# Cross attention with its stacks built on chip: two-part Q and K products in row bands, with mask, decay and maxima on the tensor engine

### What does this kernel compute?

```python
# first (L = 0)
scores = einsum('bhqd,bhkd->bhqk', qh, kh) * DH ** -0.5
attn = softmax(where(arange(Lkv)[None, :] <= arange(Lq)[:, None], scores, -inf), axis=-1)
x = x + einsum('bhqk,bhkd->bhqd', attn, vh) @ Wo.T + bo
# second (L = 1)
scores = einsum('bhqd,bhkd->bhqk', Q, K) / sqrt(8)
scores = scores - time_decay * abs(pos[:, None] - pos[None, :])
x = x + einsum('bhqk,bhkd->bhqd', softmax(scores, axis=-1), V) @ wo + bo
```

### Which lines change?

Both phases become one, `cross`. Q and K are split into two float32r parts; for each group of 512 tokens, 32 DMAs on the chip copy the parts from one SBUF tile into stacks for all eight batches at once, in which a head takes 32 rows (four products of parts times eight), and four heads lie in the four bands of 32 partitions. The maxima go through a transpose and one ScalarE copy into `MT`; a product with a constant table (`SEL`) subtracts them, and in the second attention adds the decay outside the diagonal blocks; the mask or the decay of the diagonal blocks is a product for the maxima's scores too, so VectorE only reduces. The maxima run 22 heads ahead. All values are spread into a table for eight batches in the preparation. A step computes two heads, and two heads' scores for maxima; each kind rotates over three PSUM banks.

```diff
-            QS = cut(4 * H * S, BF16)
-            KS = cut(4 * H * S, BF16)
+            QS = own("QS", B * 4 * S, F32R)
+            KS = own("KS", B * 4 * S, F32R)
...
-                sp.dma_start(scratch[L][2 * g + b].rearrange("k a r t -> r (k a) t"),
-                             parts[:, :, :, b * S:(b + 1) * S].rearrange("p k a t -> p (k a) t"))\
-                    .then_inc(stored(L, g), 16)
...
+                        if g >= 2:
+                            dve.wait_ge(n_(f"stack{g - 2}_loaded"), STACKED)
+                        dve.tensor_copy(parts[u][:, 0].bitcast(F32R), qk[u]).then_inc(n_("hi"), 1)
+                        dve.wait_ge(n_("hi"), g + 1)
+                        dve.tensor_tensor(parts[u][:, 1], qk[u], parts[u][:, 0], ALU.subtract)\
+                            .then_inc(n_("lo"), 1)
...
+                    def stack(g):
+                        p = parts[g % 2]
+                        for dst, k, halves in ((QS, 0, (0, 0, 1, 1)), (KS, 1, (0, 1, 0, 1))):
+                            for i in range(4):
+                                for c in range(4):
+                                    r = 32 * i + DH * c
+                                    sp.dma_start(dst[r:r + DH, :].bitcast(F32).rearrange("d (g c) -> d g c", g=4)
+                                                 [:, :, 2 * g * S:(2 * g + 2) * S],
+                                                 p[32 * i:32 * i + 32, halves[c], k, :])\
+                                        .then_inc(n_(f"stack{g}_loaded"), 16)
...
-            def pe_max_scores(pe, b, pos):
-                wait(pe, "max", 16 * b + pos - 1)
-                for t in range(2):
-                    last = pe.matmul(PS[:, pos % 2, t * S:t * S + KEYS[t]],
-                                     QS[0:MROW, bass.ds(slot(b) + pos * S + t * P, P)],
-                                     KS[0:MROW, bass.ds(slot(b) + pos * S, KEYS[t])], start=True, stop=True)
...
+                    def score(h, t):
+                        b, g, r = place(h)
+                        q0 = P * t if causal else 0
+                        pe.matmul(PS[:, 3 + slot(h) % 3, t * S:t * S + S - q0],
+                                  KS[r:r + 32, bass.ds(stack_col(b, g) + t * P, P)],
+                                  QS[r:r + 32, bass.ds(stack_col(b, g) + q0, S - q0)],
+                                  start=(t == 0), stop=True, skip_group_check=True)
+                    def less_max(h, t):
+                        b, g, r = place(h)
+                        q0 = P * t if causal else 0
+                        k = g if causal else g * KT + t
+                        pe.matmul(PS[:, 3 + slot(h) % 3, t * S:t * S + S - q0],
+                                  SEL[r:r + 32, k * P:(k + 1) * P],
+                                  MT[r:r + 32, (b % 2) * S + q0:(b % 2 + 1) * S],
+                                  start=False, stop=True, skip_group_check=True)
...
+                    def decay_q(a, t):
+                        r = place(a)[2]
+                        pe.matmul(PS[:, a % 3, S * t:S * t + S], EQ[r:r + 32, t * P:(t + 1) * P],
+                                  SEL[r:r + 32, 0:S], start=False, stop=True, skip_group_check=True)
+                    def bias(bk, transposed):
+                        if causal:
+                            pair = (identb[:, :], MASK) if transposed else (MASK, identb[:, :])
+                            return pe.matmul(diagonal(bk), pair[0], over(pair[1], 2), start=False, stop=True,
+                                             skip_group_check=True)
+                        for a in range(2):
+                            last = pe.matmul(diagonal(bk), DEC[:, a * P:(a + 1) * P], over(DIST[:, :], 2),
+                                             start=False, stop=True, skip_group_check=True)
+                        return last
+                    def step(heads, ahead):
+                        if heads:
+                            wait(pe, "exp", slot(heads[1]) - 2)
+                            if heads[0] % H == 0:
+                                pe.wait_ge(n_("exp"), max_slot(heads[0] // H) + 1)
+                        if ahead:
+                            wait(pe, "max", ahead[1] - 2)
+                        for t in range(2):
+                            for h in heads:
+                                score(h, t)
+                            for a in ahead:
+                                score_q(a, t)
+                        for t in range(2):
+                            for h in heads:
+                                less_max(h, t)
+                            if not causal:
+                                for a in ahead:
+                                    decay_q(a, t)
+                        for a in ahead:
+                            bias(a % 3, False).then_inc(n_("A"), 1)
+                        for h in heads:
+                            bias(3 + slot(h) % 3, True).then_inc(n_("S"), 1)
+                    def maxima(b):
+                        pe.wait_ge(n_("mp"), b + 1)
+                        wait(pe, "exp", max_slot(b) - 2)
+                        for t in range(2):
+                            last = pe.transpose(PS[:, 3 + max_slot(b) % 3, t * P:(t + 1) * P],
+                                                MX[:, t].rearrange("p i r -> p (i r)"), ident[:, :])
+                        last.then_inc(n_("S"), 1)
...
-                    for t in range(2):
-                        last = dve.tensor_tensor_reduce(junk[:, 2 * (pos % 4) + t, 0:KEYS[t]],
-                                                        PS[:, pos % 2, t * S:t * S + KEYS[t]],
-                                                        bias[:, t, 0:KEYS[t]], 1.0, LOW, ALU.add, ALU.max,
-                                                        M[:, t, pos:pos + 1])
...
+                        dve.wait_ge(n_("A"), a + 1)
+                        dve.tensor_reduce(M[b % 2][:, :, pos_],
+                                          PS[:, a % 3, 0:NCOL].rearrange("p (x c) -> p x c", x=NBLK), AX_X,
+                                          ALU.max).then_inc(n_("max"), 1)
...
-                act.activation(PT[:, n % 4, :, 0:NCOL], PS[:, 2 + 2 * (n % 2):4 + 2 * (n % 2), 0:NCOL], ACT.Exp)\
-                    .then_inc(sem(z + "exp"), 1)
+                        act.activation(PT[:, h % 8, 0:NCOL], PS[:, 3 + slot(h) % 3, 0:NCOL], ACT.Exp)\
+                            .then_inc(n_("exp"), 1)
...
-            for a in range(3):
-                    sp.dma_start(QS[MROW + a:MROW + a + 1, bass.ds(slot(b) + f * 8 * S, 8 * S)]
-                                 .rearrange("o (h t) -> o h t", h=8),
-                                 mT[8 * a:8 * a + 8, f, :]).then_inc(sem(z + f"mrow{f}"), 16)
+                        act.activation(MT[:, (b % 2) * S:(b % 2 + 1) * S], PS[:, 3 + max_slot(b) % 3, 0:S],
+                                       ACT.Copy).then_inc(n_("exp"), 1)
...
+                    for a in range(0, LEAD, 2):
+                        if a % (2 * H) == 0:
+                            pe.wait_ge(n_(f"stack{a // (2 * H)}_loaded"), STACKED)
+                        step((), (a, a + 1))
+                    maxima(0)
+                    for n in range(NH // 2):
+                        b, m = divmod(n, 8)
+                        a = 2 * n + LEAD
+                        ahead = (a, a + 1) if a < NH else ()
+                        if ahead and a % (2 * H) == 0:
+                            pe.wait_ge(n_(f"stack{a // (2 * H)}_loaded"), STACKED)
+                        if m == 7 and b + 1 < B:
+                            maxima(b + 1)
+                        step((2 * n, 2 * n + 1), ahead)
+                        if b:
+                            if m == 3:
+                                tail1(b - 1)
+                            if m == 5:
+                                tail2(b - 1)
+                            if m == 7:
+                                tail3(b - 1)
+                        if n % 2 and n >= 3:
+                            values((n - 3) // 2)
```

More of the change, by code:

```diff
@@ L12 @@
 I32 = mybir.dt.int32
+F32R = mybir.dt.float32r
 P = 128
@@ L82, in phase @@
         def phase(run, *args):
-            result = run(*args)
+            with ExitStack() as cx:
+                run(cx, *args)
             own = [n for n in sems if not n.endswith(("_loaded", "_stored", "_stats"))]
@@ L571, in spread_values @@
[L571 to L587, removed]
@@ L606, in slot, with cross, own @@
[L606 to L613, removed]
+        STACKED = 16 * 32
+        LEAD = 22
+        NH = B * H
+        VBALL = VA[:, :].rearrange("p (b t h c) -> p b t h c", b=B, t=KTILE, h=H)
+        def cross(cx, L, stats):
+            causal = L == 0
+            z = f"y{L}_"
+            n_ = lambda s: sem(z + s)
+            KT = 1 if causal else KTILE
+            NCOL = 3 * P if causal else 2 * S
+            DIAG = slice(0, 3, 2) if causal else slice(0, 4, 3)
```

(232 more changed lines are left out.)

541 lines of the change are left out of this document (227 added, 314 removed).

### What did one profiled run look like?

One profiled execution on the slowest core, in us unless ns is written; L12 is line 12 of the kernel. 1 busy time (PEld: TensorE's weight loads), 2 busy tenths in 40 slices (PEclk: granted clock), 3 DMA queues, 4 the chain that ended last, 5 costly groups with the idle time before them and its releaser, 6 DMA issues. The chain is left out here.

```text
span 1167.5 us, 16396 instructions
## 1 busy us (share of the span) xinstructions
PE 830.0 (71%) x5238; PEld 511.0 (44%) x5238; DVE 599.7 (51%) x2123; ACT 375.3 (32%) x591; POOL 197.7 (17%) x321
## 2 busy tenths in 40 slices
PE   4657422655696966874831367788955999999998
PEld 3535301534564643542621045666735444444443
DVE  4544841444564875996293444565645233333333
ACT  3232401322355642002322023343533233333333
POOL 3331600010013125533070000000121000000000
PEclk9859755887796787996966588898975999999999
DMA  4000132111100000000014311110000000000001
GB/s 160 1 1 19 48 121 85 60 58 49 43 4 1 1 1 0 1 0 1 2 40 111 111 72 48 44 47 39 3 2 10 9 14 18 18 19 13 18 18 45
DMA packets 32683, 39.49 MB, mean 34 GB/s; under 512 B 2778, under 2 KB 27994, under 8 KB 30310
## 3 DMA queue, kind: packets, MB, share of 16 engines
q1 hardware_dynamic: 32614, 38.62, 9.9%
HBM read 29.89 MB, written 7.34 MB: 32 GB/s over the span
## 5 line engine op out<-in xcount | busy, mean ns | idle before, releaser
L963 DVE CUSTOM_DVE_ANT_0 AR<-PS,AR 128x256 bf16<-128x256 f32 (+1 forms) x512 | 174.3, 388 | 214.8 <-PE PS L860 212.8
L875 PE MATMUL PS<-AR 128*128 128x256 bf16 (+1 forms) x512 | 128.6, 279 | 114.3 <-DMA AR<-AR 114.3
L1021 ACT ACTIVATE AR<-PS 128x768 f32<-128x768 f32 (+1 forms) x128 | 117.1, 917 | 248.0 <-PE PS L880 247.6
L1781 DVE TENSOR_TENSOR AR<-PS,AR 128x512 f32<-128x512 f32 x128 | 88.5, 692 | 160.3 <-ACT AR L1753 160.3
L860 PE MATMUL PS<-AR 96*128 96x256 bf16 (+1 forms) x512 | 104.9, 293 | 52.4 <-DMA AR<-parts 48.0
L1753 ACT ACTIVATE AR<-PS 128x512 f32<-128x512 f32 (+1 forms) x132 | 78.8, 597 | 180.9 <-PE PS L1810 172.0
L1793 PE MATMUL PS<-AR 128*128 128x512 f32 x256 | 130.9, 591 | 0.5 <-DVE AR L1781 0.5
L1810 PE MATMUL PS<-AR 128*128 128x512 f32 x256 | 130.8, 592 | 0.0
L875 PEld LDWEIGHTS PS<-AR 128*128 128x128 bf16 x512 | 53.0, 104 | 138.0 <-issue 121.8
L880 PE MATMUL PS<-AR 128*128 128x128 bf16 x768 | 83.7, 230 | 0.0
L1810 PEld LDWEIGHTS PS<-AR 128*128 128x128 f32 x256 | 47.9, 188 | 62.3 <-issue 61.5
(11 more groups left out here) (261 smaller groups left out, 1289.8 us busy)
## 6 DMA issues: line engine op xcount, KB each, us to landing
AR<-parts SPq DMA_DIRECT2D x48, 192.0 KB
AR<-parts SPq DMA_DIRECT2D x16, 576.0 KB
parts<-AR SPq DMA_DIRECT2D x16, 384.0 KB, 10.2
VA<-in_ctxT SPq DMA_DIRECT2D x8, 256.0 KB, 2.6
AR<-in_wup SPq DMA_DIRECT2D x32, 64.0 KB, 1.9
AR<-in_wdown SPq DMA_DIRECT2D x32, 64.0 KB, 1.9
W<-in_wts SPq DMA_DIRECT2D x2, 768.0 KB, 10.0
AR<-AR SPq DMA_DIRECT2D x96, 4.0 KB
```

What stands on the lines that cost most here:

```text
L875: pe.matmul(bk[:, t * S:t * S + S - q0], KS[:, bass.ds(slot(b) + pos * S + t * P, P)], QS[:, bass.ds(slot(b) + pos * S + q0, S - q0)], sta ...
L963: last = dve.tensor_tensor_reduce(junk[:, 2 * (pos % 4) + t, 0:KEYS[t]], PS[:, pos % 2, t * S:t * S + KEYS[t]], bias[:, t, 0:KEYS[t]], 1.0 ...
L1021: act.activation(PT[:, n % 4, :, 0:NCOL], PS[:, 2 + 2 * (n % 2):4 + 2 * (n % 2), 0:NCOL], ACT.Exp)\
L1781: dve.tensor_tensor(hw[c % 2], PS[:, 6 + c % 2, :], si[c % 2], ALU.mult)\
```

### How long did it take before?

| what | before |
|---|---|
| median of 3 runs | 1171.53 us (1168.48 to 1172.87) |
| the profiled execution's span | 1167.5 us |
| TensorE busy | 830.0 us (71%) |
| weight loads busy | 511.0 us (44%) |
| VectorE busy | 599.7 us (51%) |
| ScalarE busy | 375.3 us (32%) |
| GpSimd busy | 197.7 us (17%) |
| bytes moved by DMA | 39.49 MB, of which HBM read 29.89, written 7.34 |

### What did the forecast say?

Neither cross attention was bound by one engine throughout; TensorE's waits of 114.3 and 48.0 us for DMA lay on the path. Savings of 35 + 33 + 17 = 85 us off 1171.5 gave 1087 us, range 1010 to 1180.

### What happened to the run time?

New time over old: 1.0395, so slower.

The changed kernel takes 1216.62 us in the median (1214.06 to 1219.12) against 1171.22 us (1168.48 to 1172.87), a ratio of 1.0395 with a 95% interval of 1.0368 to 1.0421. The profiled execution spans 1216.8 us against 1167.5.

What follows compares the result with a forecast made beforehand.

Steps and rivals of the forecast that it cites:

- Start-up gains little: Start-ups before both main loops: two of four stack copies must land before preparation ends; 5 us saved first, 12 second.
- The first loop, 35 us saved by the forecast: First attention's main loop: 1.2 us a step of two heads plus 0.7; 64 steps take about 120 us against 155.
- The second loop, 33 us saved by the forecast: Second attention's main loop: 64 steps of two heads take about 150 us against 183.
- The mis-sized term: TensorE's step of two heads in the second attention: 24 matmuls where 20 stood, row bands overlapping, estimated at 1.6 us.
- The 0.7 us allowed a step: Both main loops: three banks a ring make a step wait for the preceding pair's older head; 0.7 us covers that and values.
- The rival way to the other side: Both loops: multi-pass float32r or non-overlapping bands, steps 2.8 and 3.6 us, about 1225 us; chance of slower 0.16.
- The time forecast, 1087 us: Whole kernel: 85 us saved off 1171.5, about 1087 us; chance 0.79 of faster by over 0.5%.

### Why was the prediction wrong?

**The main cause.** The kernel became slower because each attention builds its stacks with 128 small copies from one queue, and its main loop waits until the last of them is issued. A copy holds SyncE's queue for 0.71 us, 91 us in all, and the block of instructions in which they are issued, behind which the loop stands, closes only then. The start-ups (from the feed-forward's end to the first step of two heads) grew by 40.0 and 39.4 us, against a change of the whole span of 49.3 us. When the last two groups' copies were issued in the loop's block in place of the preparation's, with nothing else changed, the time was 1149.6 us in place of 1216.6. When the split parts also had four buffers in place of two, the context's loads went ahead of the copies, and only the first group's copies were issued ahead of the loop, it was 1093.5 us. All 128 copies were still made in both.

**The step that failed: "Start-up gains little", 17 us saved.** The prediction saw that the two buffers force two groups' copies to land before the preparation ends. It put no duration on a copy, and missed that the preparation's block also ends behind all four groups' issue. Measured, the two start-ups together lost 79.4 us, 96 more than forecast; the second loop fell short of its forecast by 33 us and the first by 8. The trace of before had a price for an issue, had it been asked for SyncE's queue: there, the loads of 192 and 576 KB into the stacks took 0.7 us each to issue where nothing stood ahead of them (three in 2.20 us, one in 0.69). 128 times 0.7 is 90 us.

```profile
685.84 2.20 SPq L600 DMA_DIRECT2D AR<-parts  x3
688.08 0.69 SPq L603 DMA_DIRECT2D AR<-parts  x1
```

**That the queue's pace goes by the count of copies and not by their bytes** was tested by splitting each copy in two: the issue of a half stayed at 0.71 us, and the time, of a single run, rose by 184 us. The bytes are a limit nearly as tight all the same. At the 72 to 95 GB/s that the changed kernel's trace shows, the 8.4 MB of an attention's 128 copies take 88 to 117 us, and copies of 64 KB were still landing after the last was issued. With the copies shared between SyncE's and ScalarE's queues two of the four runs took 1164.4 and 1169.8 us and the others 1188, an issue of SyncE's took 1.11 us in the mean of 48, and the two queues together moved 103 GB/s at a DMA share of 0.54. What sets this second limit was not tried; it is no fixed rate, for with four buffers the copies ran at 140 GB/s from 180 to 190 us. The Trainium skill, "DMA: Bandwidth & Descriptors", section "Why a DMA increments its semaphore by 16 and not by 1", says that a copy runs on the largest number of engines up to 16 that divides the slowest dimension on both its sides; a copy from 32 partitions to 8 would then run on 8 of 16. The trace's shares, 0.55 with one queue and 0.54 with two, lie a little above the half that this gives, so they agree roughly.

**The first loop, 35 us saved by the forecast, was right in mechanism.** The step of two heads was put at 1.2 us of TensorE and takes 1.21 (301.81 to 303.02 us). The loop went from 160.8 to 133.4 us, 27 us less and 13 more than the 120 forecast. The forecast had counted the loop before to its last value products, 155 us, and not to the last residual addition, 160.8.

**The second loop, 33 us saved by the forecast, saved 0.3.** The mis-sized term is the step: it was put at 1.6 us and takes 1.82, which is 14 us over 64 steps. The sixteen products in row bands overlap, 0.68 us in all; the eight full-array products of the decay, 0.14 us each, are the larger part. The 0.7 us allowed a step for the wait on its PSUM banks and for the value products was near: the cycles of 2.34 and 2.82 us have a mean of 2.58, 0.76 above the step. 64 of these are 165 us; the other 17 us of the loop's 182.3 lie in the transposes and output products of each batch (steps that hold some start up to 3.28 us apart), the first four steps at half clock (15.5 us in place of some 10), and the 8 us from the last step's start to the last batch's end, all of which the sum left out. With one of the decay's two parts left out the loop took 156.2 us and the kernel 1191.4 in place of 1216.6: the decay's products lie on the chain.

**The rival way to the other side** was that float32r products take several passes or do not overlap between bands, at 2.8 and 3.6 us a step. It gave 1225 us, close to the 1216.6 measured, and that is luck, for it was not the cause: the steps take 1.2 and 1.8 us, and neither loop became longer. The Trainium skill, "TensorE: Matmul & The Clock Gate", section "Measured speedup vs the span model", gives a measured speedup of 3.07 times for four row tiles of 512 columns. The trace agrees in kind, though no run here shows one row tile alone: groups of four products of 256 columns, each about 280 ns long, start 0.11 us apart.

**The time forecast, 1087 us, was nearly reached by the kernel with four buffers, 1093.5, but by other terms.** That is luck too: its start-ups are 43 us shorter than before in place of 17 (67.5 and 77.8 against 88.5 and 100.2), and its loops 32 us shorter in place of 68 (134.6 and 176.8 against 160.8 and 182.6).

### What carries over to other kernels?

Count the DMAs that a change adds, multiply by the issue time that the queue's own timeline shows, and set that against the stretch that must wait for them. Work out the bytes beside it, at a rate that a trace shows: here the two sums, 91 us of issue and 88 to 117 us of bytes, were alike, and what paid most in the runs was a loop that waits for fewer of the copies. Then look for what closes behind the issue: the end of a block waits for the queue's whole list, though the next stage needs only its first part, and a buffer that is reused waits for the landing. When a DMA round trip is replaced by copies, compare the waits one for one: here TensorE's two DMA waits of 162.3 us in all became waits of 173.7 us for the context and for the block's end.

### What did the runs show of the hardware?

A copy of 64 KB in 32 pieces from 32 partitions to 8 and a copy of half the bytes both took 0.71 us of SyncE's queue, while a load of 256 KB from DRAM to 128 partitions took 0.33 to 0.44 in the kernel after. The share of the DMA engines did not follow the rate: 0.55 at 95 GB/s (183 to 214 us after), 0.30 at 92 GB/s with four buffers (190 to 210 us), 0.14 at 46 GB/s with the copies split (210 to 300 us). Why the same copies took more of the engines' time in one stretch than in another was not found:

```profile
183.00:214.00 31.00, 0.00 (x0) 0.00 (x0) 0.85 (x1) 0.00 (x0) 0.00 (x0) 0.50 0.55 95
```

```profile
210.00:300.00 90.00, 0.00 (x0) 0.00 (x0) 1.92 (x2) 0.00 (x0) 0.00 (x0) 0.50 0.14 46
```

TensorE's granted clock was 0.50, its lower level of 1.2 GHz, in the leading steps after the idle start-up (214 to 235 us), 0.77 from 236 to 260 us and 1.00 from 260 to 282. At the lower level a leading step of the second attention took 2.73 us, and a step of two heads 3.49 (728.79 to 732.28 us) in place of 2.34.
